# The first products, the last attention unit and a few PSUM banks of a four-layer transformer kernel, in another order

### What is the reference?

```python
def _L0_xattn_ref(emb, context, Wq, Wk, Wv, Wu, bu, ...):       # 16 heads of 64
    q, k, v = emb @ Wq.T, context @ Wk.T, context @ Wv.T        # by heads
    q, k = _layernorm(q, qn_w, qn_b), _layernorm(k, kn_w, kn_b) # over each head's 64
    attn = softmax(einsum('bhqd,bhkd->bhqk', q, k) / 8)
    return (attn @ v by heads) @ Wu.T + bu

x = x + tanh(g_xattn[0]) * _L0_xattn_ref(_layernorm(x), ctx, ...)
x = x + tanh(g_ffn[0]) * _L0_ffn_ref(_layernorm(x), ...)
x = x + tanh(g_xattn[1]) * _L1_xattn_ref(ctx, _layernorm(x), ...)  # 8 heads, keys of ctx and x
x = x + tanh(g_ffn[1]) * _L1_ffn_ref(_layernorm(x), ...)           # top 2 of 8 experts
# layers 2 and 3 follow
```

### What does the change do?

In the first pair the norm of the first sample of `x` no longer stands in the schedule: its statistics are made ahead of the centring of wk0 and wq0, and it is applied between the two. `fold` moves from ahead of the schedule to behind the first product with the keys' weights and the first transposes; it now fills the slots T0 to G1, ScalarE's copies of it follow the first tile's squares, and the first half of the folded values is multiplied after the queries of the second tile. S0 and S1 are free from the start. The constants' signal counts four instead of five, and the small scaled vectors have their own wait.

In the last of the 16 units of layer 0 VectorE does both steps that GpSimd did (the subtraction from PSUM, without ScalarE's copy, and the multiplication). `mix_tile` waits for each of its two units' transposes just before the half of the products that reads them, where it waited for both before the first product. At the start of layer 1 two steps take other banks (`early()`: T0, T1, G0, G1 in turn) in place of G0. The transposes, logits and gates that choose the experts of sample 0 come one unit later.

```diff
         do("clear_keys0", 0)
-    norm(0, 0)
+    else:
+        norm(0, 0)
     for s in range(NS if pair else 0):
...
     for n in range(len(tiles) + 2):
-        if not pair and n in (1, 6):
-            do("values0", 0, n // 6, gen(), gen())
+        if not pair and n == 6:
+            do("values0", 0, 1, gen(), gen())
         if not pair and n == 2:
...
             do("queries0", *tiles[n], slot)
+        if not pair and n == 1:
+            do("values0", 0, 0, gen(), gen())
         if pair and n == 0:
...
                 do("values0", 0, h, gen(), gen())
-        if n == 0:
+        if n == 0 and pair:
             norm_turn(0, 0)
+        if n == 0 and not pair:
+            do("norm_turn", 0, 0, S1)
         if not pair and n == 1:
...
             do("head_norm", *tiles[n], slot)
+        if not pair and n == 0:
+            do("fold")
+            do("add_bias", 0, 0)
         if n >= 2:
...
         if k in (1, 2, 3, 6, 7):
-            do(*first[5 + (1, 2, 3, 6, 7).index(k)], spare(k))
+            do(*first[5 + (1, 2, 3, 6, 7).index(k)], early() if k == 1 else spare(k))
         if k == 4:
...
         if k % NT == (k == half + 5) and k != half + 4 and k - k % NT + NT < n:
-            do("queries1", *units[k - k % NT + NT][:2], spare(k))
+            do("queries1", *units[k - k % NT + NT][:2], spare(k) if k else early())
         if k in (5, half + 12):
...
                 do("turn_probs1", *units[k - 2], k - 2, r, turn())
-        if k == half + 12:
+        if k == half + 13:
             do("norm_turn", 3, 0, spare(k))
-        if k == half + 13:
+        if k == half + 14:
             do("logits", 3, 0, spare(k))
-        if k - half in (14, 16, 18):
-            gates(3, 0, (k - half - 14) // 2)
-        if k == half + 20:
+        if k - half in (15, 17, 19):
+            gates(3, 0, (k - half - 15) // 2)
+        if k == half + 21:
             do("places", 0, spare(k))
...
-            return l == 0 and k % 2 == 1
+            return l == 0 and k % 2 == 1 and k < 2 * NS * NT - 1
...
                     load_x(1, 0)
-            sp.wait_ge(consts_ready.sem, 5)
+            sp.wait_ge(consts_ready.sem, 4)
             for s in range(NS):
...
                             half = slice(64 * r, 64 * r + 64)
-                            last = mm(psum[:, 512 * (2 * g + r) + 128 * m:512 * (2 * g + r) + 128 * m + 128],
+                            last = mm(slot(T0 + 2 * g + r, 128, at=128 * m),
                                       wv0[half, 4 * g + m, :], wu0[half, 4 * g + m, :])
...
                 pe.wait_ge(fold_kept.sem, 4)
+                if it[0] == 0:
+                    pe.wait_ge(consts_ready.sem, 4)
                 take(i)
...
                 else:
-                    pe.wait_ge(*(probs_ready if l == 0 else exp_ready).at(l, s, hf, t))
+                    pe.wait_ge(*(exp_ready if l else last_probs if k == 2 * NS * NT - 1 else probs_ready).at(l, s, hf, t))
                 take(i)
...
             def mix_tile(s, t, k, i):
+                read(i, "v0", s, 1, 1)
+                take(i)
                 for hf in range(2):
                     read(i, "tp", 0, s, hf, t, 1)
-                read(i, "v0", s, 1, 1)
-                take(i)
-                for hf in range(2):
                     for c in range(CHUNKS):
...
-            fold()
             need(pe, "ident")
-            pe.wait_ge(consts_ready.sem, 5)
-            pe.wait_ge(loaded_small.sem, 16 * NSMALL)
             for pair in range(PAIRS):
...
+            def fold():
+                for g in range(2):
+                    act.wait_ge(folded.sem, g + 1)
+                    for r in range(2):
+                        f(mix0[:, 8 * g:8 * g + 8, :].rearrange("p (m r) e -> p m r e", r=2)[:, :, r, :],
+                          slot(T0 + 2 * g + r).rearrange("p (m e) -> p m e", m=4), ACT.Copy)\
+                            .then_inc(fold_kept.sem, 1)
+                for n in range(4):
+                    act.wait_ge(fold_kept.sem, n + 1)
+                    act.sem_inc(free[T0 + n].sem, 1)
+
             def fold_values1(i, j):
...
                 p = KEYS if k == 4 else 128
+                act.wait_ge(centred_small.sem, 5)
                 act.wait_ge(*filled[i].at("tq", s, k, h))
...
             f(gates_t[:, :], vec[:, a:a + 8], ACT.Tanh).then_inc(gates_tanh.sem, 1)
-            act.wait_ge(consts_ready.sem, 5)
-            for i in (T0, T1, G0, G1):
+            act.wait_ge(consts_ready.sem, 4)
+            for i in (S0, S1):
                 act.sem_inc(free[i].sem, 1)
-
-            for g in range(2):
-                act.wait_ge(folded.sem, g + 1)
-                for r in range(2):
-                    f(mix0[:, 8 * g:8 * g + 8, :].rearrange("p (m r) e -> p m r e", r=2)[:, :, r, :],
-                      psum[:, 512 * (2 * g + r):512 * (2 * g + r) + 512].rearrange("p (m e) -> p m e", m=4), ACT.Copy)\
-                        .then_inc(fold_kept.sem, 1)
-            for g in range(2):
-                act.wait_ge(fold_kept.sem, 2 * g + 2)
-                act.sem_inc(free[S0 + g].sem, 1)
             for pair in range(PAIRS):
...
             def normalise(l, s, hf, t, k):
+                if k == 2 * NS * NT - 1:
+                    return
                 pool.wait_ge(*rsum_ready.at(l, s, hf, t))
...
             pool.memset(ctx_pad[:, :, PAD + KEYS:], 0.0).then_inc(consts_ready.sem, 1)
-            pool.wait_ge(consts_ready.sem, 5)
+            pool.wait_ge(consts_ready.sem, 4)
+            it[0] = 0
+            norm_stats(0, 0)
             for pair in range(PAIRS):
...
                                      AX, ALU.add))
-                v.reciprocal(rsum[:, k % 4, 1, :], rsum[:, k % 4, 0, :]).then_inc(*rsum_ready.mark(l, s, hf, t))
+                last = v.reciprocal(rsum[:, k % 4, 1, :], rsum[:, k % 4, 0, :])
+                if k < 2 * NS * NT - 1:
+                    last.then_inc(*rsum_ready.mark(l, s, hf, t))
+                    return
+                link(last)
+                pr = unit_probs[k % 4].rearrange("p (h k) -> p h k", h=8)
+                v.tensor_tensor(pr, pr, rsum[:, k % 4, 1, :].unsqueeze(2).broadcast_to([128, 8, KEYS]), ALU.mult)\
+                    .then_inc(*last_probs.mark(l, s, hf, t))
...
             v.memset(arenaB[:], 0.0).then_inc(consts_ready.sem, 1)
+            it[0] = 0
+            norm_stats(0, 0)
             need(dve, "ident")
...
                 dve.sem_inc(centred.sem, 1)
+                if n == 0:
+                    it[0] = 0
+                    norm_apply(0, 0)
             dve.wait_ge(loaded_small.sem, 16 * NSMALL)
...
             v.tensor_scalar(scaled[:, 13:14], V("ar"), 0.3, None, ALU.mult).then_inc(centred_small.sem, 1)
-            dve.wait_ge(centred_small.sem, 5)
-            dve.sem_inc(consts_ready.sem, 1)
-
-            dve.wait_ge(consts_ready.sem, 5)
+
+            dve.wait_ge(consts_ready.sem, 4)
             for pair in range(PAIRS):
```

More of the change, by code:

```diff
@@ L634, in program @@
         probs_ready = signal("probs_ready")
+        last_probs = signal("last_probs")
         probs1_ready = signal("probs1_ready")
@@ L934, in mix_tile @@
             def mix_tile(s, t, k, i):
-                for hf in range(2):
-                    read(i, "tp", 0, s, hf, t, 1)
                 read(i, "v0", s, 1, 1)
@@ L939, in mix_tile @@
                 for hf in range(2):
+                    read(i, "tp", 0, s, hf, t, 1)
                     for c in range(CHUNKS):
@@ L1193, in cycle_out @@
                 last.then_inc(*filled[i].mark("cyo", s))
-            parts = dict(warm=warm, norm_turn=norm_turn, values0=values0, queries0=queries0, turn_queries=turn_queries,
+            parts = dict(warm=warm, fold=fold, norm_turn=norm_turn, values0=values0, queries0=queries0, turn_queries=turn_queries,
                          scores=scores, turn_probs=turn_probs, mix_values=mix_values, mix_tile=mix_tile,
@@ L1423, in cycle @@
                 last.then_inc(*free[i].mark("cy", s, c, stage, half))
-            parts = dict(split_seen=split_seen, fold_values1=fold_values1, fold_keys1=fold_keys1, norm_turn=norm_turn, repeat_context=repeat_context, head_norm=head_norm, head_root=head_root,
+            parts = dict(fold=fold, split_seen=split_seen, fold_values1=fold_values1, fold_keys1=fold_keys1, norm_turn=norm_turn, repeat_context=repeat_context, head_norm=head_norm, head_root=head_root,
                          turn_queries=turn_queries, exp=exp, less_max=less_max,
```

### What does the profiler show before the change?

The page is one execution under the profiler, slowest core; times in us unless marked ns, Lnnn a source line. Parts: engine busy times, 40 slices in busy tenths (PEclk is TensorE's granted clock), DMA queues, the critical chain, the costliest instruction groups (busy, mean ns, idle before and its releaser), DMA issues.

```text
span 1361.7 us, 24355 instructions
## 1 busy us (share of the span) xinstructions
PE 1260.4 (93%) x9050; PEld 1124.3 (83%) x9050; DVE 782.9 (57%) x2119; ACT 706.7 (52%) x1494; POOL 200.9 (15%) x192
## 2 busy tenths in 40 slices
PE   5898999999999889999987989999999998899998
PEld 4697799999997767879965968999999876587898
DVE  6675655666337647653357836656653475586432
ACT  5664566665434454455447535666553445545543
POOL 1054100002242002000012620000103220110000
PEclk9999999999999999999999999999999999999999
DMA  7000000004483000000000000000138430000000
GB/s 287 1 1 1 1 1 1 2 1 169 153 289 142 17 1 5 1 1 17 1 16 1 1 1 1 1 1 1 55 131 286 157 140 1 1 1 1 1 9 8
DMA packets 30531, 64.94 MB, mean 48 GB/s; under 512 B 3375, under 2 KB 19025, under 8 KB 29649
## 3 DMA queue, kind: packets, MB, share of 16 engines
q1 hardware_dynamic: 15728, 49.56, 10.3%
q10 hardware_dynamic: 12640, 9.62, 2.2%
q0 software_dynamic: 2048, 4.20, 1.0%
HBM read 54.33 MB, written 9.04 MB: 47 GB/s over the span
## 4 chain that ended last, share of the span: by engine, by line
PE 73%; DVE 13%; ACT 5%; issue 3%; DMA 3%; POOL 2%; SPq 0%; DVEq 0%; ACTq 0%; POOLq 0%
PE psum L799 63%; PE psum L846 10%; DVE nmax L1642 2%; DMA arenaA<-rows_dram 2%; DVE probs L1646 1%; DVE xn L1578 1%; ACT probs L1219 1%; DVE probs L1722 1%; POOL rows_dram L1500 1%; ACT arenaA L1219 1%; DVE arenaC L1630 1%; ACT arenaB L1219 1%; DMA rows_dram<-xn,row_at 1%; DVE arenaA L1952 1%; DMA moe<-in_w_folds_dram 1%
## 5 line engine op out<-in xcount | busy, mean ns | idle before, releaser
L1219 ACT ACTIVATE arenaB<-psum 128x512 f32<-128x512 f32 x448 | 167.8, 427 | 95.5 <-PE psum L846 94.6
L1219 ACT ACTIVATE arenaA<-psum,vec 128x512 f32<-128x512 f32 (+1 forms) x208 | 125.4, 614 | 151.9 <-PE psum L799 151.3
L799 PE MATMUL psum<-arenaD,arenaB 128*128 128x128 f32 (+2 forms) x1440 | 184.0, 276 | 9.7 <-ACT arenaB L1219 6.9
L799 PE MATMUL psum<-moe,arenaA 128*128 128x128 f32 x1504 | 185.4, 278 | 3.3 <-DVE gt L1751 1.6
L799 PEld LDWEIGHTS psum<-arenaD,arenaB 128*128 128x128 f32 (+1 forms) x1440 | 174.7, 193 | 14.9 <-ACT arenaB L1219 13.9
L799 PEld LDWEIGHTS psum<-moe,arenaA 128*128 128x128 f32 x1504 | 178.9, 194 | 8.4 <-issue 3.8
L1219 ACT ACTIVATE probs<-probs,nmax 128x589 f32<-128x589 f32 x128 | 101.0, 789 | 146.4 <-DVEq L1725 146.1
L846 PE MATMUL psum<-w_first,probs 128*128 128x128 f32 (+2 forms) x1120 | 159.7, 273 | 4.0 <-POOL probs L1526 2.5
L1722 DVE CUSTOM_DVE_ANT_0 probs<-psum,shift 128x589 f32<-128x589 f32 x128 | 98.7, 771 | 77.6 <-PE psum L799 75.2
L1466 POOL TENSOR_TENSOR rs<-ve,half_power 128x4 f32<-128x4 f32 x32 | 33.4, 1043 | 741.7 <-DVE ve L1573 690.7
L846 PEld LDWEIGHTS psum<-w_first,probs 128*128 128x128 f32 (+2 forms) x1120 | 131.1, 143 | 10.7 <-POOL probs L1526 2.9
(11 more groups left out here) (222 smaller groups left out, 2031.6 us busy)
## 6 DMA issues: line engine op xcount, KB each, us to landing
moe<-in_w_moe_dram SPq DMA_DIRECT2D x60, 512.0 KB, 5.4
moe<-in_w_moe_dram SPq DMA_DIRECT2D x2, 4096.0 KB, 12.9
moe<-in_w_folds_dram SPq DMA_DIRECT2D x3, 1024.0 KB, 10.6
outs_dram<-arenaC ACTq DMA_DIRECT2D x8, 384.0 KB, 5.5
rows_dram<-arenaB SPq DMA_DIRECT2D x2, 960.0 KB, 12.8
arenaA<-rows_dram SPq DMA_DIRECT2D x2, 768.0 KB, 5.6
arenaA<-rows_dram ACTq DMA_DIRECT2D x2, 768.0 KB, 10.4
w_l<-in_w_l_dram ACTq DMA_DIRECT2D x1, 1500.0 KB, 15.9
```

What stands on the lines that cost most here:

```text
L799: return nc.tensor.matmul(out, lhsT, rhs, start=start, stop=stop, skip_group_check=shared)
L1219: return nc.scalar.activation(out, in_, func, **kw)
```

### How fast was the old version?

| | before |
|---|---|
| time, median of three runs | 1369.03 us (1367.67 to 1374.53) |
| the profiled execution's own time | 1363.48 us |
| its span in the trace | 1361.7 us |
| TensorE matmul busy | 1260.4 us, 93% |
| TensorE weight load busy (overlaps) | 1124.3 us, 83% |
| VectorE busy | 782.9 us, 57% |
| ScalarE busy | 706.7 us, 52% |
| GpSimd busy | 200.9 us, 15% |
| mean granted TensorE clock | 0.991 |
| chain that ended last | TensorE 73%, VectorE 13%, ScalarE 5%, issue 3%, DMA 3%, GpSimd 2% |

### Faster or slower?

New time over old: 0.9884, so faster.

The kernel with the change took 1354.42 us (median of four executions, 1352.06 to 1361.19), the kernel before 1368.52 us (four executions): a ratio of 0.9884, 95% interval 0.984 to 0.9928, so 14.1 us less. The four executions came with a mean granted TensorE clock of 0.992, 0.992, 0.988 and 0.986 of full speed. The profiled one is the slowest of them: 1361.19 us at 0.986, span 1359.4 us, where the profiled execution of before had a span of 1361.7 us at 0.991. The two traces differ by 2.3 us, the medians by 14.1, so the total of one trace cannot be read as the effect. Its places can.

What follows compares the result with a forecast made beforehand. The prediction took TensorE to bound the kernel, its matmuls busy for 93% of the span. Its terms, 6 + 3 + 0.5 - 0.5 = 9 us saved, gave 1360 us, with a range of 1355 to 1367.

Steps and rivals of the forecast that it cites:

- the end of layer 0's attention: Last products of layer 0's attention: earlier copy and split wait shorten TensorE's wait and slow products, 3 us per pair, 6 in all.
- the two banks: Start of layer 1: new banks for two steps that waited 1.18 and 0.83 us; 1.5 of 2.0 us per pair, 3 in all.
- the later gates: Gates of layer 1 moved later: worth about 0.5 us, as TensorE hardly waits there.
- the first steps: Kernel start: first product may start 2.65 us sooner, but the fold's 3.65 us are paid behind it; 0.5 us lost, once.
- the part of the 3 us that was to come from the clock: End of layer 0's attention: 6.44 us of wait and products shrink to about 2.5 at full clock, 4.1 at low.

### Why was the prediction wrong?

**The main cause of the measured outcome.** In three places, each in both pairs, TensorE waited for another engine because of the order of the program, and the change takes these waits out or shortens them: ahead of the products with the folded values at the end of layer 0's attention (2.34 us, now 0.59 or less), at the start of layer 1 (1.18 and 0.83 us, of which 0.97 come back) and ahead of the placing of the experts' rows (1.11 us, now none). Made alone and put to the same clock, the last attention unit with its split wait is worth 3.1 us, the two other banks at the start of layer 1 are worth 2.7, the later gates and placing 2.5; the change without its first steps 9.2 and the whole 10.1. Timed again in ten executions the whole took 1358.96 us against 1369.53, 10.6 us less. The other 3 to 4 us of the first 14.1 go with the clock: its four executions were granted 0.9895 on average, the 56 of the kernel before 0.9868, and at 1.26 us for each 0.001, the slope fitted to all executions, that is 3.4 us. Why those four got a higher clock, and whether the change had a part in it, stays open.

**The total.** The prediction counted 6 us for the end of layer 0's attention, 3 for the two banks, 0.5 for the later gates and 0.5 lost for the first steps, together 9 us and 1360 us, with 1355 to 1367 as the range. The first timing, 1354.42, lies 0.6 us below it. Two steps failed. The term for the later gates was far too small: 0.5 us where 2.5 were measured at the same clock. And the clock that a handful of executions happens to get was put at nothing, though the profiled execution of before (1363.48 us) already stood 5 us below the median; by the fit it made 3.4 us of the first 14.1, and one and the same kernel, the changed one, ran from 1351.8 to 1364.89 us in ten executions. The term for layer 0's end was too large, 6 us where 3.1 were measured. That the sum of 9 us still stands close to the 10 us measured at the same clock is luck: the two errors nearly cancelled.

**The later gates, "worth about 0.5 us: TensorE hardly waits there".** This step was wrong in size by a factor of five, and in what it looked at: the gates, and not the placing of the rows, which moves with them. Before, the placing's product stood in the same unit and bank as the next head's queries, waited 1.11 us for VectorE to empty that bank, and the 16 matmuls behind it took 1.82 and 1.93 us; with the later gates alone they follow without a wait and take 1.06 and 1.28 (the stretch is 2.41 us shorter in the first pair, 2.47 in the second). At the same clock 2.5 us are left for both pairs, about the two waits; most of the rest of the 4.9 us in the traces is slow products, which stood behind that wait in six of eight passages and in none of the eight without it.

**The end of layer 0's attention, "3 us saved per pair".** The mechanism was right, the size was off: alone it measured 1.73 and 1.85 us in the trace, and 3.1 us for both pairs at the same clock where 6 was forecast. The split wait did bring the products forward, and their wait fell from 2.34 to 0.59 us. What failed is the part of the 3 us that was to come from the clock: the 20 products behind the wait still took 4.13 us in place of 4.10 (3.55 in the whole change, whose transposes ahead of them were slow too, 1.19 us in place of 0.77), not the 2.40 of the full clock. A longer wait ahead of those transposes, 2.16 us in place of 1.23, looks like a loss and is none, because they start 8.39 us behind GpSimd's last norm step with the change and without it.

**The two banks, "1.5 of the 2.0 us per pair".** Right: with them alone 1.79 and 1.83 us in the trace, 2.7 us in all at the same clock. The waits of 1.18 and 0.83 us are gone, and 0.97 us come back as a wait for ScalarE.

**The first steps, "0.5 us lost, once".** Near enough in sum, wrong in its reasons. The prediction held that the fold's 3.65 us ran mostly while TensorE could not have begun anything else (by its own row, the first 1.0 us), because ScalarE frees the first slots only behind its gates row. The first product of the changed kernel started at 11.46 us, 0.75 us before that row began, as soon as VectorE had centred the weights. And the fold was not 3.65 us of work: moved behind the first product it took 2.14, while the product, now first, took 3.67 in place of 1.91. Here what stands first runs slowly, whichever it is. Alone and put to the same clock the first steps are worth 0.4 us, as the difference between the change with and without them 0.8; neither is clear of the scatter.

**What the trace seems to give back.** The experts' rows come back from memory, and in the first trace of the change TensorE, 5.2 us earlier than before, waited 3.31 us for them (first pair), not 1.31, and then ran the next eight products in 2.05 us in place of 1.06. That a wait grows because TensorE comes earlier is not shown: with the first steps alone TensorE came 4 us later and waited 3.60, with the two banks alone it waited 3.17, and with the change less its first steps it came 4.5 us earlier and waited 1.84. In the same trace the places of the change add up to 11.9 us, first steps included; the stretches in which these rows arrive lost 3.96 and 2.50, slow passages behind other waits included, and in the six traces of the experiments they came out between 1.26 us shorter and 5.22 longer than before. At the same clock nothing is missing: the three parts made alone add up to 8.3 us, and together they measured 9.2.

The Trainium skill, "TensorE: Matmul & The Clock Gate", section "What's actually happening", says that the gate has only two rates in the traces it looks at, half and full. The rows agree: the same group of eight products takes 1.06 or 2.05 us when all of it runs at one rate, and times between, as 1.51, come as such a stretch ends.

### What carries over to other kernels?

When steps are moved together, price each one by the bank it takes and by who empties that bank: the later gates, priced at 0.5 us, gave 2.5, because a product that moved with it had shared a bank with the next head's queries. A wait that differs between two traces is not yet an effect of the change: the first wait for rows from memory in a pair was 0.72 to 3.60 us in kernels with the old gates and 0.54 to 4.21 with the later ones, so look for it in kernels that leave the place alone before explaining it. And where the time of one kernel spreads by over 1%, take its granted clock beside each execution and compare at equal clock, or time it often: four executions said 14 us, ten said 10.6.

### What was not expected of the hardware?

The clock of a single-core kernel that keeps TensorE 93% busy differed from execution to execution (0.978 to 0.994 for the kernel before), and the time with it, by 1.26 us for each 0.001. In the traces low stretches come behind waits of TensorE, but not behind each. Behind the five longest waits for the rows, 3.17 to 4.21 us, the next eight products ran at half rate (2.04 or 2.05 us); of two waits of 1.84 us one was followed by half rate (2.05) and one by full rate (1.13), and one of 2.72 by full rate too (1.13). Nor do low stretches come behind waits alone: from 36 to 44 us TensorE was busy for 8.00 of 8 us, with 48 one-column products begun at 33 us and what followed them, and the granted clock was 0.79 in the kernel before and 0.57 in the first trace of the change. The wait of 1.11 us ahead of the old placing is in every trace without the later gates, and its length never changes. The products behind it were slow in six of those eight passages (four kernels, two pairs each; in the run with only the two banks it was fast in both pairs), and in none of the eight passages recorded with the later gates. Why one execution falls there and another does not stays open.
